# Last mixture: the experts' rows in 16 tiles of 256 places and 7 tiles of 128 places, in place of 23 of 256

**Trace summary.** How to read it: one execution, slowest core, us unless ns; L and a number is a source line. 1 busy time by engine, 2 the same in 40 slices (tenths; PEclk the granted TensorE clock), 3 DMA queues, 4 the chain that set the end, 5 groups by cost and what they waited for, 6 DMA issues and landing times. The chain is left out here.

```text
span 2049.0 us, 29588 instructions
## 1 busy us (share of the span) xinstructions
PE 1986.3 (97%) x11805; PEld 1581.5 (77%) x11805; DVE 947.9 (46%) x1576; ACT 766.9 (37%) x1210; POOL 660.3 (32%) x634
## 2 busy tenths in 40 slices
PE   5998999999999999999999999999999999999997
PEld 4775787788888888888888888656666667899996
DVE  6776423213122122222222245787677765766664
ACT  4564512112112121121211222465565655247774
POOL 4465111121111212111121237446464323135574
PEclk9999999999999999999999999999999999999998
DMA  5233101003021030010100002734344330179994
GB/s 199 77 139 103 52 1 46 22 1 131 14 103 42 1 123 21 21 42 1 42 21 21 26 1 54 171 78 99 84 104 89 73 119 32 42 240 269 273 267 103
DMA packets 91337, 171.32 MB, mean 84 GB/s; under 512 B 10864, under 2 KB 35952, under 8 KB 88240
## 3 DMA queue, kind: packets, MB, share of 16 engines
q1 hardware_dynamic: 80896, 148.96, 23.8%
q0 software_dynamic: 10304, 20.47, 4.5%
HBM read 131.51 MB, written 54.13 MB: 91 GB/s over the span
## 5 line engine op out<-in xcount | busy, mean ns | idle before, releaser
L1610 POOL TENSOR_TENSOR ML<-MT,MH 128x512 fp32r<-128x512 f32 x128 | 164.9, 1292 | 791.2 <-ACT MH L1412 791.1
L1554 DVE SCALAR_TENSOR_TENSOR X<-PS,WT,X 128x512 f32<-128x512 f32 x128 | 96.1, 750 | 391.0 <-PE PS L57 390.6
L1412 ACT ACTIVATE MH<-MT 128x512 fp32r<-128x512 f32 x128 | 80.9, 632 | 512.1 <-DVE MT L1481 512.1
L55 PE MATMUL PS<-HH,Wg0h 128*128 128x512 f32 x512 | 201.1, 393 | 0.1
L56 PE MATMUL PS<-HL,Wg0h 128*128 128x512 f32 x512 | 200.3, 391 | 0.0
L57 PE MATMUL PS<-HH,Wg0l 128*128 128x512 f32 x512 | 200.2, 391 | 0.0
L55 PE MATMUL PS<-Wd0h,MH 128*128 128x512 f32 x512 | 199.7, 390 | 0.1
L55 PE MATMUL PS<-HH,Wu0h 128*128 128x512 f32 x512 | 199.7, 390 | 0.0
L56 PE MATMUL PS<-HL,Wu0h 128*128 128x512 f32 x512 | 199.4, 389 | 0.0
L56 PE MATMUL PS<-Wd0l,MH 128*128 128x512 f32 x512 | 199.4, 389 | 0.0
L57 PE MATMUL PS<-HH,Wu0l 128*128 128x512 f32 x512 | 199.4, 389 | 0.0
(11 more groups left out here) (494 smaller groups left out, 4273.0 us busy)
## 6 DMA issues: line engine op xcount, KB each, us to landing
RAW<-Wd SPq DMA_DIRECT2D x23, 1536.0 KB
HH<-Kd SPq DMA_DIRECT2D x48, 256.0 KB, 4.2
HL<-Qd SPq DMA_DIRECT2D x48, 256.0 KB, 6.4
STG<-in_Wg SPq DMA_DIRECT2D x8, 1024.0 KB, 5.2
STG<-in_Wu SPq DMA_DIRECT2D x8, 1024.0 KB, 5.2
STG<-in_Wd SPq DMA_DIRECT2D x8, 1024.0 KB, 5.5
X<-in_x SPq DMA_DIRECT2D x16, 256.0 KB, 7.8
Vd<-VO SPq DMA_DIRECT2D x16, 256.0 KB, 2.0
```

The lines of the kernel that those rows point to most:

```text
L55: e.matmul(out_, a_[0], b_[0], start=start, stop=False)
L1412: e.activation(M[0][:, f, :], MT[i % 2][:, :], ACT.Copy).then_inc(m_h, 1)
L1554: e.scalar_tensor_tensor(X[:, k, :], PS[:, bank["d", 4 * n + q], :], WT[:, k, x:x + 1], X[:, k, :], ALU.mult, ALU.add).then_inc(d_x, 1)
L1610: e.tensor_tensor(M[1][:, f, :], MT[i % 2][:, :], M[0][:, f, :].bitcast(f32), ALU.subtract).then_inc(m_l, 1)
```

**Timings so far.**

| what | value |
|---|---|
| time, median of 3 | 2051.7 us (2047.97 to 2056.06) |
| the profiled execution's own time | 2050.75 us |
| its span in the profile | 2049.0 us |
| mean granted TensorE clock | 0.992 |
| TensorE busy over the span | 1986.3 us (97%) |
| VectorE busy | 947.9 us (46%) |
| ScalarE busy | 766.9 us (37%) |
| GpSimd busy | 660.3 us (32%) |
| last mixture's routed tiles in the span | from about 1815 us to about 2030 us |

**Computes.**

```python
h = _rmsnorm(x, rms_weight)              # (4, 512, 512)
ht = h.reshape(-1, d)                    # 2048 rows of 512
probs = softmax(ht @ router_w)           # 8 experts
topv, topi = jax.lax.top_k(probs, 2)
topv = topv / jnp.sum(topv, axis=-1, keepdims=True)
w_dense = zeros((t, e)).at[arange(t)[:, None], topi].set(topv)
g = jnp.einsum('td,edf->tef', ht, w_gate)
u = jnp.einsum('td,edf->tef', ht, w_up)
eo = jnp.einsum('tef,efd->ted', silu(g) * u, w_down)
moe = jnp.einsum('te,ted->td', w_dense, eo)
sh = silu(ht @ sw_gate) * (ht @ sw_up) @ sw_down
x = x + tanh(g_ffn[1]) * (moe + sh)
```

**Modification.** The routed tiles become 16 whole ones and 7 of 128 places. Each expert's rows fill tiles of 256 places, and a remainder of at most 128 rows goes to a small tile. `ORDER` runs two whole tiles and a small one in turn, six times, then four whole ones and a small one. A small tile takes one block instead of two, its gates and ups have the rows as the stationary side and 256 columns of weights moving, and its hidden block, which so comes out with rows on the partitions, is turned by two transposes on TensorE after the next tile's gates. The lists have 40 columns in place of 46; `positions` and `experts_of_tiles` have more steps; and the making of the lists is spread otherwise over the shared tiles: `list_rows(0)` moves from behind the downs of tile 3 into tile 5, `list_rows(1)` from inside tile 5 to its end, and `listed` to the end of VectorE's work on tile 5.

```diff
+        ORDER = [k // 3 * 2 + k % 3 if k % 3 < 2 else 16 + k // 3 for k in range(18)] + [12, 13, 14, 15, 22]
+        NC = 40
+        def half(i):
+            return i >= R0 and ORDER[i - R0] >= 16
+        def in_list(i):
+            at = ORDER[i - R0]
+            return (at + 16,) if at >= 16 else (2 * at, 2 * at + 1)
+        def blocks(i):
+            return range(1 if half(i) else 2)
+        def upto(i):
+            return sum(len(blocks(k)) for k in range(i))
...
         def gate_up(e, i, which):
-            for f in range(2):
+            for f in range(0 if half(i) else 2):
                 for c in range(4):
                     at = 256 * c + P * f
                     last = mm3(e, PS[:, bank, 256 * f:256 * f + 256], weights(j, which, at, P),
                                both(TT, ALL, i % 2, c), c == 0, c == 3)
+            for c in range(4 if half(i) else 0):
+                last = mm3(e, PS[:, bank, 0:256], both(TT, ALL, i % 2, c, slice(0, P)),
+                           weights(j, which, 256 * c, 256), c == 0, c == 3)
...
+        def turn_hidden(e, i):
+            e.wait_ge(*u_mul(i + 1))
+            for f in range(2):
+                last = e.transpose(PS[:, HIDDEN, f * P:(f + 1) * P], MT[i % 2][:, 0, f * P:(f + 1) * P], ident[:, :])
+            last.then_inc(turned, 1)
...
         def down(e, i):
-            for q in range(2):
+            for q in blocks(i):
...
         def pe(e):
                     if i:
                         gate_up(e, i, "g")
+                    if half(i - 1):
+                        turn_hidden(e, i - 1)
...
                     if i == 5:
-                        list_rows(e, 1)
+                        list_rows(e, 0)
                     gate_up(e, i, "u")
...
                 if i:
                     down(e, i - 1)
-                if i == 4:
-                    list_rows(e, 0)
+                if i == 5:
+                    list_rows(e, 1)
...
         def dve(e):
                     if i == 4:
-                        row_numbers(e, 1)
+                        halves_of_tiles(e)
                     elif i == 5:
-                        listed(e)
+                        columns(e, 2)
+                        columns(e, 3)
...
                     product(e, i)
+                    if i == 4:
+                        columns(e, 0)
...
                 elif i == 3:
                     shares(e, c)
                     positions(e, c)
-                    halves_of_tiles(e)
-                    columns(e, 0)
+                elif i == 4:
                     columns(e, 1)
-                elif i == 4:
+                    row_numbers(e, 1)
                     experts_of_tiles(e, c)
-                    columns(e, 2)
-                    columns(e, 3)
+                elif i == 5:
+                    listed(e)
...
         def gather_tile(e, i):
-            for q in range(2):
-                n = 2 * (i - R0) + q
+            for q, n in zip(blocks(i), in_list(i)):
                 e.indirect_dma_start(TOK[t][:, q, :], None, Hd,
                                      bass.IndirectOffsetOnAxis(ap=ROWG[:, n:n + 1], axis=0)).then_inc(ld_tok[t], 16)
```

More of the change, by code:

```diff
@@ L2295, in second_mixture, with halves @@
         PARTS = [(h, which) for which in "gud" for h in range(2)]
+        ORDER = [k // 3 * 2 + k % 3 if k % 3 < 2 else 16 + k // 3 for k in range(18)] + [12, 13, 14, 15, 22]
[9 more added lines that the diff above has]
+            return sum(len(blocks(k)) for k in range(i))
+        def halves(i):
+            return sum(half(k) for k in range(i))
         ph = ExitStack()
@@ L2336, in second_mixture @@
         IPU, IP, IR = sb("IPU", [P, 1], u32), sb("IP", [P, 1]), sb("IR", [P, 1])
-        M256, LOW, IA, ID = sb("M256", [P, 8]), sb("LOW", [P, 8, 8]), sb("IA", [P, 46]), sb("ID", [P, 16])
+        M256, LOW, IA, ID = sb("M256", [P, 8]), sb("LOW", [P, 8, 8]), sb("IA", [P, NC]), sb("ID", [P, 16])
         TOP, WGT, POS, PB, PA = (sb(n, [P, 2, 16]) for n in ("TOP1", "WGT", "POS", "PB", "PA"))
@@ L2340, in second_mixture @@
         OPU, PBU = (sb(n, [P, 2, 16], u32) for n in ("OPU", "PBU"))
[L2341 to L2344, removed]
+        TOT, TLS, S8 = sb("TOT", [P, 8]), sb("TLS", [P, 7, 8]), sb("S8", [P, 8, 8])
+        HOT, EXP, EX2 = sb("HOT", [P, 24, 8]), sb("EXP", [P, 24]), sb("EX2", [P, 24])
+        WHOLE, HALF = sb("WHOLE", [P, 24]), sb("HALF", [P, 24])
+        ROWU, ROWG, WTU = sb("ROWU", [P, NC], u32), sb("ROWG", [P, NC], u32), sb("WTU", [P, 24], u32)
+        ROWF, CNT, CNL = sb("ROWF", [P, NC]), sb("CNT", [P, NC]), sb("CNL", [P, NC])
         WGH, WGL = sb("WGH", [P, 2, 16], f32r), sb("WGL", [P, 2, 16], f32r)
@@ L2351, in second_mixture @@
         added = sem("added")
+        turned = sem("hidden_turned")
         row_w, row_made = ([sem(f"{n}{i}") for i in range(2)] for n in ("row_w", "row_made"))
@@ L2396, in rows8, with turned_hidden @@
             return v.unsqueeze(1).to_broadcast([P, n, 8])
-        TURN, GATE, UP, DOWN, COUNT, LIST = (3, 5), 2, 4, 6, 3, 5
+        TURN, GATE, UP, DOWN, COUNT, LIST, HIDDEN = (3, 5), 2, 4, 6, 3, 5, 3
+        def turned_hidden():
+            return PS[:, HIDDEN, 0:256].rearrange("p (f t) -> p f t", f=2)
         def logits_at(k):
@@ L2417, in load_expert @@
             raw_free(e, j)
-            row = nc.values_load(WTU[0:1, j - 1:j], engines=[mybir.EngineType.SP], min_val=0, max_val=896,
+            row = nc.values_load(WTU[0:1, ORDER[j - 1]:ORDER[j - 1] + 1], engines=[mybir.EngineType.SP], min_val=0, max_val=896,
                                  skip_runtime_bounds_check_because="the expert's number is held to 7, times 128")
@@ L2467, in list_rows @@
                 for t in range(8):
-                    last = e.matmul(PS[:, LIST, 0:138], OHB[i % 2][:, t, :], OHA[turn][:, 8 * (i % 2) + t, :],
+                    last = e.matmul(PS[:, LIST, 0:3 * NC], OHB[i % 2][:, t, :], OHA[turn][:, 8 * (i % 2) + t, 0:3 * NC],
                                     start=i == 0 and t == 0, stop=i == 3 and t == 7)
@@ L2473, in turn_tile @@
             if i >= R0:
-                e.wait_ge(ld_tok[(i - R0) % 3], 32 * ((i - R0) // 3 + 1))
+                e.wait_ge(ld_tok[(i - R0) % 3], 16 * sum(len(blocks(k)) for k in range(R0 + (i - R0) % 3, i + 1, 3)))
             else:
@@ L2479, in turn_tile @@
             for c in range(4):
-                for r in range(2):
+                for r in blocks(i):
                     src = TOK[(i - R0) % 3][:, r, :] if i >= R0 else HB[2 * i + r]
-                    last = e.transpose(PS[:, c // 2, 256 * (c % 2) + r * P:256 * (c % 2) + (r + 1) * P],
+                    at = P * c if half(i) else 256 * c + P * r
+                    last = e.transpose(PS[:, at // 512, at % 512:at % 512 + P],
                                        src[:, c * P:(c + 1) * P], ident[:, :])
@@ L2510, in down @@
             e.wait_ge(*m_l(i + 1))
-            for q in range(2):
+            for q in blocks(i):
                 if i:
-                    e.wait_ge(*d_out(2 * i - 1 + q))
+                    k = max(k for k in range(i) if q in blocks(k))
+                    e.wait_ge(*d_out(upto(k) + q + 1))
                 elif q == 0:
@@ L2542, in pe @@
                             h_logits(e, k, logits_at(k))
+                elif half(N - 1):
+                    turn_hidden(e, N - 1)
                 if i:
                     down(e, i - 1)
-                if i == 4:
-                    list_rows(e, 0)
+                if i == 5:
+                    list_rows(e, 1)
         def exponents(e):
@@ L2564, in weight_high @@
                 i = last_of(j - 2)
-                e.wait_ge(*USED[which]((2 if which == "d" else 1) * (i + 1)))
+                e.wait_ge(*USED[which](upto(i + 1) if which == "d" else i + 1))
             e.activation(by_halves(W[j % 2][0][which], which), unsorted(part(RAW[j % 2], which), which), ACT.Copy).then_inc(w_h.sem, 1)
@@ L2573, in tile_high @@
                 e.wait_ge(a2["c_mm"], 128)
-            for h in range(2):
+            if half(i):
+                e.activation(TT[0][:, i % 2, :, 0:P], four(0), ACT.Copy).then_inc(x_h.sem, 2)
+            for h in () if half(i) else range(2):
                 e.activation(TT[0][:, i % 2, 2 * h:2 * h + 2, :], PS[:, h, :].rearrange("p (c t) -> p c t", c=2),
@@ L2581, in silu @@
                 e.wait_ge(*u_mul(i - 1))
-            e.activation(SG[i % 2][:, :, :], PS[:, GATE, :].rearrange("p (f t) -> p f t", f=2),
-                         ACT.Silu).then_inc(g_silu.sem, 1)
+            if half(i):
+                e.activation(SG[i % 2][:, 0, :], PS[:, GATE, 0:256], ACT.Silu).then_inc(g_silu.sem, 1)
+            else:
+                e.activation(SG[i % 2][:, :, :], PS[:, GATE, :].rearrange("p (f t) -> p f t", f=2),
+                             ACT.Silu).then_inc(g_silu.sem, 1)
         def hidden_high(e, i):
-            e.wait_ge(*u_mul(i + 1))
+            if half(i):
```

(112 more changed lines are left out.)

**After the run.** The edit hardly moved the run time (-0.48%).

The changed kernel took 2042.6 us (median of 14 runs, 2037.15 to 2047.82) against 2051.84 us of the kernel before beside it: a ratio of 0.9952, 95% interval 0.9939 to 0.9964. That is 9 us faster; the forecast was 25 us. The profiled execution took 2038.76 us, its span is 2037.0 us, 12.0 us shorter than before.

The account below looks back on a forecast made before the run. It took TensorE to set the end in the routed tiles, DMA engines at 0.95 beside it: 2051.7 - 31.5 (small tiles) + 9 (imperfect overlap) - 3 (lists) = 2026, stated as 2027 us, 2016 to 2042 in 8 cases of 10.

Parts of the forecast that it names:

- TensorE's saving: Routed tiles: 9.5 us of TensorE for a whole tile, 5.0 us for a small one; seven small tiles save 31.5 us.
- Giving back 9 us for the DMA engines: Routed tiles: DMA 23.8 us against TensorE's 24.0 won't overlap fully; 1.3 us a small tile given back, 9 us in all.
- The sum: Whole kernel: 2051.7 - 31.5 + 9 - 3 = 2026 us, stated as 2027 us.
- The lists: List matmuls a tile later: most of TensorE's 4.92 us idle goes, VectorE has some ten more small steps; 3 us gained.
- The strongest way to slower: DMA engines already set the pace, loads and gathers start 9.5 us later, only 7 us of gathers comes off: 2054 us.

**Why the forecast of 25 us came out at 9 us.**

**The main cause.** The adds of the routed tiles' results to the output form one serial chain: GpSimd issues a tile's adds, waits until they have landed, and issues the next tile's. In the changed kernel a whole tile takes 9.3 us of this chain and a small one 7.3 us, so a small tile shortens it by about 2 us while it shortens TensorE's work by 4.5 us. The chain now sets the end: TensorE is done 27.5 us ahead of it. From its first to its last issue the chain went from 201.9 to 193.0 us, 9.0 us less, which is most of the 12.0 us that the profiled span lost. With the adds sent in turn to two tensors, so that each tile's adds wait for those of the tile before the last, the changed kernel took 2018.03 us, 0.985 of the kernel before instead of 0.995, and the end came 11.9 us after TensorE's; the same edit in the kernel before gave 0.999. (The second tensor was not summed into the output there: the edit prices the chain and is no faster kernel.)

**TensorE's saving: nearly right.** The forecast counted 9.5 us for a whole tile and 5.0 us for a small one, 31.5 us for seven, from the distances of matmul starts. Whole tiles started 9.37 us apart before, and two whole ones and a small one took 23.6 us once the adds went to two tensors, which leaves 4.9 us for the small one. From the transposes of the second routed tile to its last matmul's end TensorE took 185.8 us in the changed kernel with two chains of adds, and 214.4 us in the kernel before with the same edit: 28.6 us. Of the 2.9 us short of the forecast 1.9 are waits of TensorE, 0.6 of them for weights that VectorE had yet to split.

**Giving back 9 us for the DMA engines: the wrong reason.** The forecast took the DMA engines, 0.95 busy, as level with TensorE, and gave back 9 us for poor overlap. That same stretch of TensorE did shrink by only 23.0 us with one chain of adds (214.6 to 191.6 us), close to 31.5 - 9, but by luck: 5.8 us of what was missing came back when the adds got two chains, with the same transfers, at 295 GB/s. The forecast also let a small tile halve its indirect transfers, gathers and adds. Dropped places write nothing, and the indirect queue's bytes over the whole span fell by 1.85 MB (20.47 to 18.62), which is what the seven blocks no longer gathered come to (7 x 0.26 MB). (The Trainium skill, in "Perfetto Trace Analysis", section "Identifying the Most-Contended Engine", advises to judge DMA by bytes moved and not by occupancy, which 16 engines make misleading. The traces agree: at a share of 0.95 to 0.96 they moved 275 GB/s in one kernel and 295 in another.)

**The sum: the step that failed.** It took what TensorE saves off the time, "TensorE sets the end", as if the time from TensorE's last matmul to the span's end stayed as it was. In the profiled executions that time went from 13.6 to 27.5 us: of the 25.9 us by which TensorE was done earlier 13.9 were lost, and 12.0 came off the span. (TensorE's 25.9 us are 23.0 us in the routed tiles, 0.8 around the lists, and 2.1 by which the two executions differed ahead of both.) By the medians the forecast of 2027 us missed by 15.6 us. The chain could have been read ahead of the change. GpSimd's adds in the kernel before from 1816 to 2040 us (busy us, mean ns; idle us before them and what ended it):

```profile
L2854 POOL DMA_INDIRECT out<-OB,ROWU x45 | 80.7, 1793 | 74.5 <-DMA out<-OB,ROWU 59.9 <-issue 8.7 <-ACT OB L2602 6.0
```

They were idle for 74.5 us, 59.9 us of them waiting for adds to land, and the starts of a tile's adds stood 9.7 us apart through the first 18 steps, against TensorE's 9.37. The forecast used the queue's bytes and busy share and not its round trip.

**What the empty tiles hid.** The end of 13.6 us before the change was short because the kernel before's last four tiles held no row: three steps of its chain there took 7.4, 5.3 and 5.3 us. At the changed kernel's end three steps of whole tiles that hold rows took 7.9, 7.9 and 7.7 us, also with nothing else in flight. An estimate from these: with full tiles at its end the kernel before would have ended some 5 us later, so about 5 of the 13.9 us lost are owed to where the empty tiles stood. No run had other inputs.

**The lists: 3 us forecast, 0.8 to 2.4 measured.** From the last router matmuls in the second shared tile to the transposes of the second routed one the kernel before took 79.4 us and the changed one 78.6 (78.0 and 77.0 us in the two runs of it with other edits). TensorE's idle time ahead of the first list matmuls went from 4.92 us to 2.45; where the rest of the gain went was not followed up.

**The strongest way to slower** supposed that loads and gathers start a whole tile later. The first gather was issued 2.6 us later (1797.46 in place of 1794.82 us), and TensorE didn't wait for it. Its other half, that something beside TensorE sets the pace, came true, but with a chain of round trips in place of the engines' throughput, and so for part of the saving only.

**Rows as the stationary side**, half of the change, bought nothing here: with the weights stationary in the small tiles as well the kernel took 0.9955 of the time before, against 0.9952. On TensorE two whole tiles and a small one took 25.9 us so, against 23.6 us with rows stationary and two chains: 2.3 us a small tile, which the adds hide.

What stays open: why a full block's add takes 5 us to land when nothing but the block before it is in flight. A whole tile's step of 9.3 us on average was 7.7 to 7.9 us at the end, where the weights' loads and gathers were over; no run took those transfers away while TensorE was at work.

**What to carry to other kernels.**

Before counting on a saving of the busiest engine, look for a serial round trip beside it, issue, landing, next issue, and compare its step with that engine's step: here 9.7 us stood beside 9.37 us, and of the 25.9 us by which the engine was done earlier 13.9 came back as a longer end. Busy shares and bytes don't show such a chain; the distances between successive issues of one wait do. A finer tile helps a chain of round trips only by the part of the step that scales with the tile: 2 us of 9.3 here, where it was 4.5 of 9.37 on TensorE.

**What the runs showed of the hardware.**

The time in which an add of one block (128 places, 2 KB a row) landed hung on its rows and on what else was in flight. From issue to landing in the changed kernel (start us, us, what):

```profile
1855.85 6.79 DMA out<-OB,ROWU
...
1937.56 6.53 DMA out<-OB,ROWU
...
2013.09 5.23 DMA out<-OB,ROWU
...
2020.95 5.02 DMA out<-OB,ROWU
```

The first row is a small tile with 128 rows, the second row a small tile without any, both beside loads of weights and gathers. The last two are the second blocks of tiles with 256 and 247 rows, after TensorE's end, where the adds' queue is the only one that moves anything. In the kernel before, after TensorE's end too, the second block of a tile without a row:

```profile
2035.89 2.72 DMA out<-OB,ROWU
```

So with nothing else but the block issued before it in flight, an add that wrote nothing took 2.72 us and one of 119 or 128 rows 5.0 to 5.2 us. Beside the other transfers an add without a row took 6.1 to 6.5 us (three small tiles) and one of 128 rows 6.8 us.

The Trainium skill, in "DMA: Bandwidth & Descriptors", section "Anatomy of one DMA — SWDGE (gpsimd) path", gives about 2.0 us and the bytes at 436 GB/s, an estimate of 2.6 us for these 0.26 MB. The changed kernel's adds of full blocks took 5 us and more, also beside nothing but one other block of 0.26 MB, and there the measurement decides.
